# Expert slots of 128 rows, worked in pairs, in a graph layer with a routed feed-forward

### What does this kernel compute?

```python
logits = xt @ Wr + br
probs = softmax(logits); top_p, top_idx = top_k(probs, 2)
weights = top_p / top_p.sum(axis=-1, keepdims=True)
xn = (xt - mu) * rsqrt(var + LN_EPS)
xe = xn[None] * ln_g[:, None] + ln_b[:, None]          # 8 experts
h = gelu(einsum('end,edh->enh', xe, W1) + b1[:, None])  # 256 -> 1024
y = einsum('enh,ehd->end', h, W2) + b2[:, None]         # 1024 -> 256
out = sum over the two chosen experts of weights * y
```

### What does the change do?

A slot block of one expert has 128 rows instead of 256. That gives 56 slots, worked two at a time as 28 blocks of 256 rows; the halves of a block have each their own expert number. In the up pass each half has its own six matmuls of 128 rows per chunk. Gelu and VectorE's split are done once for each half, as scale and bias are the expert's. The down pass, the transposes, the gathers and the scatters keep their shapes per block.

```diff
 PART = 10
 LO_DVE = 3
 OH = 6
-SLOT_ROWS = 256
+SLOT_ROWS = 128
+PAIR = 2 * SLOT_ROWS
 U = 2
 LOW = 64
 XN_SCALE = 1024.0
...
     NCH = NPAD // CH
     ST = (2 * N + E * (SLOT_ROWS - 1)) // SLOT_ROWS
     SC = ST * SLOT_ROWS // P
-    NB = ST // U
+    PT = ST // 2
+    NB = PT // U
     HIGH = NPAD // LOW
     HIGH_POOL = 16
     DUMP = 2 * NPAD
     EW = E * KD * H
     assert KD == 2 and ET * P >= EDGES and FULL == ROWS - 1 and 0 < TAIL <= 4 * P and ROWS <= P
-    assert ST % U == 0 and NPAD % CH == 0 and (LOW + HIGH) * ET <= 4 * EW - 2 * KD * D and NPAD < 2 ** 15
-    assert 2 * LOW == P and SLOT_ROWS == 2 * P
+    assert PT % U == 0 and ST % 2 == 0 and NPAD % CH == 0 and (LOW + HIGH) * ET <= 4 * EW - 2 * KD * D and NPAD < 2 ** 15
+    assert 2 * LOW == P and SLOT_ROWS == P
 
     CB1, CG = 0, E * KH
     CB = CG + E * KD
...
             def turn(b, first):
                 for i in range(U):
                     n = b * U + i
-                    e = act.value_load(exp_i[0:1, ds(n, 1)], min_val=0, max_val=E - 1)
+                    es = [act.value_load(exp_i[0:1, ds(n * 2 + h, 1)], min_val=0, max_val=E - 1) for h in range(2)]
                     act.wait_ge(s_xgT, n + 1)
                     if not first:
                         act.wait_ge(s_h1, (n - 1) * 4)
...
                         if c % 2 == 0:
                             act.wait_ge(s_h1, n * 4 + (c // 2 + 1))
                         if c % 4 == 0 and not (first and i == 0):
-                            act.wait_ge(s_hs, n * 4 + (c // 2 - 2))
-                        act.activation(HF[:, c * SLOT_ROWS:(c + 1) * SLOT_ROWS], PH[:, c * SLOT_ROWS:(c + 1) * SLOT_ROWS],
-                                       ACT.Gelu, bias=params[:, ds(e * KH + c, 1)],
-                                       scale=sc1[:, ds(e, 1)]).then_inc(s_gelu, 1)
+                            act.wait_ge(s_hs, n * 8 + (c - 4))
+                        for h in range(2):
+                            r = slice(c * PAIR + h * SLOT_ROWS, c * PAIR + (h + 1) * SLOT_ROWS)
+                            last = act.activation(HF[:, r], PH[:, r], ACT.Gelu, bias=params[:, ds(es[h] * KH + c, 1)],
+                                                  scale=sc1[:, ds(es[h], 1)])
+                        last.then_inc(s_gelu, 1)
             turn(0, True)
             with act.Fori(1, NB) as b:
                 turn(b, False)
...
                     pe.wait_ge(s_xt, n)
                 for h in range(2):
                     for q in range(4):
-                        last = pe.transpose(P16[:, q * SLOT_ROWS + h * P:q * SLOT_ROWS + (h + 1) * P],
+                        last = pe.transpose(P16[:, q * PAIR + h * P:q * PAIR + (h + 1) * P],
                                             XGr[2 * i + h][:, q * P:(q + 1) * P], ident16[:])
                 last.then_inc(s_xgT, 1)
 
-            def up(n, e, i, first):
+            def up(n, es, i, first):
                 pe.wait_ge(s_xt, n + 1)
                 for c in range(KH):
                     if not first and c % 2 == 0:
                         pe.wait_ge(s_gelu, (n - 1) * KH + (c + 2))
-                    q = 0
-                    for k in range(KD):
-                        for w, v in ((W1hi, 0), (W1hi, 1), (W1lo, 0)):
-                            last = pe.matmul(PH[:, c * SLOT_ROWS:(c + 1) * SLOT_ROWS],
-                                             w[:, ds(e, 1), k, c * P:(c + 1) * P].rearrange("p a h -> p (a h)"),
-                                             XT16[i][:, v, k, :], start=(q == 0), stop=(q == 3 * KD - 1))
-                            q += 1
+                    for h in range(2):
+                        q = 0
+                        for k in range(KD):
+                            for w, v in ((W1hi, 0), (W1hi, 1), (W1lo, 0)):
+                                last = pe.matmul(PH[:, c * PAIR + h * SLOT_ROWS:c * PAIR + (h + 1) * SLOT_ROWS],
+                                                 w[:, ds(es[h], 1), k, c * P:(c + 1) * P].rearrange("p a h -> p (a h)"),
+                                                 XT16[i][:, v, k, h * SLOT_ROWS:(h + 1) * SLOT_ROWS],
+                                                 start=(q == 0), stop=(q == 3 * KD - 1))
+                                q += 1
                     if c % 2 == 1:
                         last.then_inc(s_h1, 1)
 
-            def down(n, e, first):
+            def down(n, es, first):
                 if not first:
                     pe.wait_ge(s_yr, n * 2)
                 for half in range(2):
-                    pe.wait_ge(s_hs, n * 4 + 2 * (half + 1))
+                    pe.wait_ge(s_hs, n * 8 + 4 * (half + 1))
                     for c in range(half * KH // 2, (half + 1) * KH // 2):
                         for hv, w in ((HHI, W2hi), (HHI, W2lo), (HLO, W2hi)):
                             for h in range(2):
-                                last = pe.matmul(PA[h][:, 0:D], hv[:, c * SLOT_ROWS + h * P:c * SLOT_ROWS + (h + 1) * P],
-                                                 w[:, ds(e, 1), c, :].rearrange("p a d -> p (a d)"),
+                                last = pe.matmul(PA[h][:, 0:D], hv[:, c * PAIR + h * P:c * PAIR + (h + 1) * P],
+                                                 w[:, ds(es[h], 1), c, :].rearrange("p a d -> p (a d)"),
                                                  start=(c == 0 and w is W2hi and hv is HHI),
                                                  stop=(c == KH - 1 and hv is HLO))
                     last.then_inc(s_y, 1)
 
-            def expert(n):
-                return pe.value_load(exp_i[0:1, ds(n, 1)], min_val=0, max_val=E - 1)
+            def experts(n):
+                return [pe.value_load(exp_i[0:1, ds(n * 2 + h, 1)], min_val=0, max_val=E - 1) for h in range(2)]
 
             def turn(b, first, last):
-                before = None if first else expert(b * U - 1)
-                es = [expert(b * U + i) for i in range(U)]
+                before = None if first else experts(b * U - 1)
+                es = [experts(b * U + i) for i in range(U)]
                 for i in range(U):
                     n = b * U + i
                     if not (last and i == U - 1):
...
             dve.wait_ge(s_b2, 16)
             dve.wait_ge(s_routed, 1)
 
-            def expert(n):
-                return dve.value_load(exp_i[0:1, ds(n, 1)], min_val=0, max_val=E - 1)
-
-            def result(n, e, b, i, first):
+            def experts(n):
+                return [dve.value_load(exp_i[0:1, ds(n * 2 + h, 1)], min_val=0, max_val=E - 1) for h in range(2)]
+
+            def result(n, es, b, i, first):
                 for h in range(2):
                     j = 2 * i + h
                     if h == 0:
                         dve.wait_ge(s_y, n * 2 + 2)
                     if not first:
                         dve.wait_ge(s_sc[j], b * 16)
-                    dve.scalar_tensor_tensor(out=Y[j], in0=PA[h][:, 0:D], scalar=sc2[:, ds(e, 1)],
-                                             in1=b2bc[:, ds(e, 1), :].rearrange("p a d -> p (a d)"),
+                    dve.scalar_tensor_tensor(out=Y[j], in0=PA[h][:, 0:D], scalar=sc2[:, ds(es[h], 1)],
+                                             in1=b2bc[:, ds(es[h], 1), :].rearrange("p a d -> p (a d)"),
                                              op0=ALU.mult, op1=ALU.add).then_inc(s_yr, 1)
 
-            def split(n, e, half, first):
-                c0, c1 = half * KH // 2 * SLOT_ROWS, (half + 1) * KH // 2 * SLOT_ROWS
+            def quarter(v, half, h):
+                v = v.rearrange("p (c t) -> p c t", t=PAIR)
+                return v[:, half * KH // 2:(half + 1) * KH // 2, h * SLOT_ROWS:(h + 1) * SLOT_ROWS]
+
+            def split(n, es, half, first):
                 dve.wait_ge(s_gelu, n * KH + (half + 1) * KH // 2)
                 if not first:
                     dve.wait_ge(s_y, n * 2 + (half - 1))
-                dve.tensor_scalar(HHI[:, c0:c1], HF[:, c0:c1], shs[:, ds(e, 1)], None, ALU.mult).then_inc(s_hs, 1)
-                dve.wait_ge(s_hs, n * 4 + (2 * half + 1))
-                dve.scalar_tensor_tensor(out=HLO[:, c0:c1], in0=HF[:, c0:c1], scalar=shs[:, ds(e, 1)],
-                                         in1=HHI[:, c0:c1], op0=ALU.mult, op1=ALU.subtract).then_inc(s_hs, 1)
-
-            def step(n, e, before, b, i, first_tile, first_turn):
-
-                split(n, e, 0, first_tile)
+                for h in range(2):
+                    dve.tensor_scalar(quarter(HHI, half, h), quarter(HF, half, h), shs[:, ds(es[h], 1)], None,
+                                      ALU.mult).then_inc(s_hs, 1)
+                for h in range(2):
+                    dve.wait_ge(s_hs, n * 8 + (4 * half + h + 1))
+                    dve.scalar_tensor_tensor(out=quarter(HLO, half, h), in0=quarter(HF, half, h),
+                                             scalar=shs[:, ds(es[h], 1)], in1=quarter(HHI, half, h),
```

(19 more changed lines are left out.)

### What did one profiled run look like?

The page is one execution under the profiler, slowest core; times in us unless marked ns, Lnnn a source line. Parts: engine busy times, 40 slices in busy tenths (PEclk is TensorE's granted clock), DMA queues, the critical chain, the costliest instruction groups (busy, mean ns, idle before and its releaser), DMA issues.

```text
span 1268.3 us, 24440 instructions
## 1 busy us (share of the span) xinstructions
PE 758.3 (60%) x6252; PEld 589.9 (47%) x6253; DVE 649.2 (51%) x1807; ACT 329.2 (26%) x581; POOL 614.2 (48%) x671
## 2 busy tenths in 40 slices
PE   0398655565555323232323848329999999999960
PEld 0396533332233211212212417217888888888850
DVE  2914545555455655555555776743444434434437
ACT  0004511111111000000001675204444444344410
POOL 2500077777777777777777400162433443334320
PEclk9999966667666555555555855559999999999995
DMA  4002554444444444444444142001111111111117
GB/s 131 2 1 71 167 211 136 134 136 135 130 136 133 136 135 134 134 135 133 136 132 127 34 135 78 26 18 33 44 47 41 50 50 41 43 48 48 43 54 275
DMA packets 65965, 121.59 MB, mean 96 GB/s; under 512 B 11111, under 2 KB 42507, under 8 KB 65678
## 3 DMA queue, kind: packets, MB, share of 16 engines
q0 software_dynamic: 26112, 71.34, 18.7%
q1 hardware_dynamic: 39658, 49.82, 11.7%
q10 hardware_dynamic: 164, 0.05, 0.0%
HBM read 99.73 MB, written 21.43 MB: 96 GB/s over the span
## 4 chain that ended last, share of the span: by engine, by line
PE 44%; DMA 26%; DVE 11%; issue 11%; POOL 4%; DVEq 2%; ACT 1%; SPq 1%; POOLq 0%; ACTq 0%
DMA R<-message_table,idx_ring 20%; PE ph L903 13%; PE pa L918 13%; PE ph L701 4%; PE pa L752 2%; PE ph L787 2%; PE ph L752 2%; DVE WALL L995 2%; PE ph L776 2%; POOL R L465 2%; DMA xnT_table<-R 1%; DMA A<-in_src 1%; PE pb L859 1%; PE p L891 1%; POOL R L421 1%
## 5 line engine op out<-in xcount | busy, mean ns | idle before, releaser
L421 POOL DMA_INDIRECT R<-message_table,idx_ring x416 | 411.6, 989 | 233.6 <-issue 208.1
L665 ACT ACTIVATE A<-ph,params,small 128x256 f32<-128x256 f32 x256 | 130.5, 560 | 200.0 <-PE ph L903 131.7
L903 PE MATMUL ph<-A,WALL 128*128 128x256 f16 x1536 | 175.7, 275 | 0.0
L918 PE MATMUL pa<-WALL,A 128*128 x1536 | 172.9, 273 | 1.3 <-DVE R L1410 1.3
L752 PE MATMUL pa<-nst,R 128*128 128x64 f16 x896 | 75.7, 227 | 151.4 <-DMA R<-message_table,idx_ring 74.7
L495 POOL DMA_INDIRECT expert_rows<-R,route x64 | 65.5, 1024 | 206.2 <-DVE R L1410 194.5
L918 PEld LDWEIGHTS pa<-WALL,A 128*128 128x128 f16 x1536 | 150.1, 98 | 19.0 <-issue 1.6
L903 PEld LDWEIGHTS ph<-A,WALL 128*128 x1536 | 150.5, 99 | 18.1
L752 PE MATMUL ph<-nst,R 128*128 128x64 f16 x768 | 66.5, 225 | 151.1 <-DMA R<-message_table,idx_ring 113.3
L1419 DVE TENSOR_SCALAR A<-A,small 128x1024 f16<-128x1024 f32 x64 | 47.9, 748 | 201.9 <-PE pa L918 184.4
L752 PEld LDWEIGHTS pa<-nst,R 128*128 128x128 f16 x896 | 51.3, 114 | 185.0 <-issue 79.0
(11 more groups left out here) (256 smaller groups left out, 995.9 us busy)
## 6 DMA issues: line engine op xcount, KB each, us to landing
S<-in_L_ffn_W SPq DMA_DIRECT2D x16, 1024.0 KB, 5.5
R<-message_table,idx_ring POOLq DMA_INDIRECT x416, 2.7
B<-in_x SPq DMA_DIRECT2D x8, 768.0 KB, 10.7
A<-expert_rows SPq DMA_DIRECT2D x6, 1024.0 KB, 8.4
xnT_table<-R SPq DMA_DIRECT2D x25, 128.0 KB, 2.2
message_table<-R SPq DMA_DIRECT2D x25, 128.0 KB, 1.7
B<-xnT_table SPq DMA_DIRECT2D x1, 3200.0 KB, 11.0
token_table<-R SPq DMA_DIRECT2D x25, 128.0 KB, 1.7
```

The lines of the kernel that those rows point to most:

```text
L421: pool.indirect_dma_start(out=RS[:, j, :].bitcast(F16), out_offset=None, in_=t_dram[:, :], in_offset=bass.IndirectOffsetOnAxis(ap=idx_ring ...
L665: act.activation(HF[:, c * SLOT_ROWS:(c + 1) * SLOT_ROWS], PH[:, c * SLOT_ROWS:(c + 1) * SLOT_ROWS], ACT.Gelu, bias=params[:, ds(e * KH + ...
L903: last = pe.matmul(PH[:, c * SLOT_ROWS:(c + 1) * SLOT_ROWS], w[:, ds(e, 1), k, c * P:(c + 1) * P].rearrange("p a h -> p (a h)"), XT16[i][: ...
L918: last = pe.matmul(PA[h][:, 0:D], hv[:, c * SLOT_ROWS + h * P:c * SLOT_ROWS + (h + 1) * P], w[:, ds(e, 1), c, :].rearrange("p a d -> p (a ...
```

### How long did it take before?

| what | value |
|---|---|
| time, median of 3 runs | 1272.8 us (1271.77 to 1273.54) |
| span of the profiled execution | 1268.3 us |
| TensorE matmuls busy | 758.3 us (60% of the span) |
| VectorE, GpSimd, ScalarE busy | 649.2, 614.2, 329.2 us |
| expert blocks on TensorE, first transpose to last matmul | 851.90 to 1227.17 us |
| up pass (line 903), down pass (line 918) | 1536 matmuls each |
| VectorE's split (lines 1419, 1421), each x64 | 748 and 1284 ns for one |
| share of the chain that ended last: TensorE, transfers, VectorE, issue | 44, 26, 11, 11% |

### What was predicted before the run?

TensorE was taken to set the pace of the expert blocks: 14 turns totalling 336 us instead of 366 us, about 30 us less, plus one or two from routing. Predicted 1242 us, between 1228 and 1275 us.

### Faster or slower?

Change in run time: +5.0%.

The changed kernel takes 1336.92 us (median of 4 runs) against 1272.28 us before (median of 4): a ratio of 1.0505, 95% interval 1.0488 to 1.0522, so 64.6 us slower where 30 us less had been forecast. The profiled execution took 1333.53 us, with a span of 1331.7 us.

What follows compares the result with a forecast made beforehand.

Steps and rivals of the forecast that it cites:

- The 45.8 us for four blocks less: TensorE's expert blocks: removing four of 32 blocks saves 4 x 11.45 = 45.8 us.
- The one or two us forecast besides: Routing, outside the expert blocks: shorter slot lists save one or two us more.
- The pace of the up pass: TensorE's up pass: 96 matmuls at 55 to 57 ns take 5.3 to 5.5 us, 0.1 to 0.3 us more per block.
- The sum: TensorE's expert loop: 14 x (22.89 + 0.4 + 0.7) = 336 us instead of 366 us, about 30 us less.
- The rival that the prediction named: Up pass: issue or weight loads allow only about 80 ns, pass 7.7 us, kernel 1305 us; chance of slower 0.18.
- The gap at the turn: TensorE at the loop's turn: six expert loads instead of three add 0.4 to 1.0 us per turn to 1.0 us.
- The other engines: Off the path: Gelu at most about 0.48 us, ScalarE 8.7 us, VectorE 8.1 us per block, GpSimd's row transfers as before.

### Why was the prediction wrong?

**The main cause.** TensorE's sequencer, which works out register addresses and loads the expert numbers, became the limit. With the experts of TensorE's passes at fixed addresses and nothing loaded at the turn, and with the same matmuls, weight loads and work on the other engines, the changed kernel took 1213.2 us (one run) instead of 1336.9 us. With only the up pass at fixed addresses it took 1273.4 us; with two of the six loads at each turn left out, 1314.2 us.

**The 45.8 us for four blocks less: right.** Without registers on TensorE a block of the new kind took 11.05 us, and the kernel with 28 of them took 57.8 us less than the old one. Of this, 28 x (11.45 - 11.05) = 11 us are, net, the old kernel's idle time at the turn, which this run doesn't have; some 47 us are left for the four blocks. The saving was there and was eaten. The one or two us forecast besides, outside the blocks, fit too: in the profiled executions that part was 1.8 us shorter; what shortened it isn't shown.

**The pace of the up pass: the step that failed.** The prediction took 55 to 57 ns per matmul from the transposes, which have fixed addresses, so 5.3 to 5.5 us for the 96 matmuls of a pass, 0.1 to 0.3 us more per block than before. The array and the weight loads can do this: with the old kernel's up matmuls merely split in two halves, 96 ran in 5.36 us, 55.8 ns each, and the kernel took 1275.3 us. In the changed kernel the pass took 7.7 us in the first block of a turn and 7.2 us in the second. The 7.2 us are no even pace of 75 ns. The sequencer had a lead there, its first register operation coming 1.4 us ahead of the first matmul. The first 38 matmuls started 56 ns apart, on this lead; the other 58 took 5.0 us, 87 ns apart, at the pace of the sequencer. From the trace of the changed kernel: the first 38 matmuls of this pass, whose last matmul starts at 1031.1 us, and the register operations of the pass in the block before (count, duration in ns as min/median/max, first and last start us).

```profile
L908 PE MATMUL ph<-A,WALL x38: 219/219/220, 1024.0 to 1026.1; 128*128 128x128 f16 x38
L908 PEldq FUSED_REGOPS  x64: 46/46/51, 1009.6 to 1017.9; - x64
```

The sum missed a term: 64 register operations per up pass, 8.3 to 8.4 us with the matmuls issued between them, 0.13 us each. Four of them, 0.53 us, come on six matmuls: these took 655 ns before, and need only 335 ns in the change. In the split kernel the four come on twelve matmuls of 670 ns, as both halves share an address. The trace of the kernel before had this price: its 32 operations per up pass take 4.2 us, hidden under 5.24 us of matmuls; twice as many could not be hidden under 5.4 us. What the sequencer does in the 0.13 us, beyond the 46 ns recorded for the operation, isn't shown. The rival that the prediction named, about 80 ns from addresses in registers and 1305 us, had the mechanism and nearly the pace, and was given too small a chance. Of its two readings, issue and weight loads, only issue holds.

The Trainium skill, page "TensorE: Matmul & The Clock Gate", section "Wait — 56ns, not 53.3ns?", gives 55 to 56 ns from start to start for 128 columns at the higher clock; the runs with few or no register operations agree, 55.8 ns. Its section "Back-to-back issue gap" gives about 81 ns for a sustained stream of weight load and matmul at 128 columns; here that stream held 55.8 ns over passes of 96, so it is no limit of the weight load in this kernel.

**The gap at the turn: mis-sized.** The estimate was 0.4 to 1.0 us for three more expert loads; the gap grew from 0.88 to about 3.8 us, by 2.9. A load takes 0.75 to 0.78 us in the sequencer (298 ns of reading, then register operations and a range test), three of them 2.3 us. The estimate read the price of a load off TensorE's idle time. But before, the sequencer ran ahead of the array, so that queued matmuls hid part of the three loads; the idle time was what they didn't hide. In one turn of the kernel before, the three loads took the sequencer from 1036.1 to 1038.2 us, behind the loop's branch, and yet the array idled only 0.9 us. Each added load is exposed in full: leaving out two took 1.6 us off the gap. The remaining 0.6 us or so is lead lost in the up pass: with fixed addresses there, the gap fell from 3.8 to 3.2 us with all six loads in place.

**The low clock after the gap: not foreseen, and without a price here.** The granted clock by stretches of one turn of the changed kernel (us, busy of each engine, PEclk, DMA share, GB/s): the gap, the transposes, and the up pass in three parts.

```profile
1005.60:1009.40 3.80, 0.04 (x1) 0.00 (x0) 2.99 (x6) 0.00 (x0) 1.85 (x2) 0.82 0.09 34
1009.40:1010.30 0.90, 0.85 (x9) 0.88 (x10) 0.00 (x0) 0.00 (x0) 0.56 (x2) 0.50 0.01 0
1010.30:1012.30 2.00, 2.00 (x22) 2.00 (x20) 0.00 (x0) 0.00 (x0) 1.19 (x2) 0.50 0.18 66
1012.30:1014.30 2.00, 2.00 (x21) 2.00 (x20) 0.00 (x0) 1.02 (x3) 0.97 (x2) 0.50 0.47 129
1014.30:1018.20 3.90, 3.88 (x61) 3.64 (x58) 0.00 (x0) 3.23 (x10) 0.00 (x0) 0.93 0.00 1
```

A clock of 0.50 is 1.2 of 2.4 GHz. After the idle 3.8 us the transposes and the first part of the up pass ran at it, and transposes and up pass took 1.01 + 7.72 = 8.73 us instead of 0.45 + 7.19 = 7.64 us in the second block of the turn. These 1.1 us look like the price of the clock, but the first pass also begins with less lead: the sequencer's first register operation came 0.7 us ahead of its first matmul, in the second pass 1.4 us. From the first register operation to the last, the pass at the low clock took 8.3 us and the one at full clock 8.4 us. The run with two of the six loads left out at each turn settles it, as its clock fell behind only 7 of the 13 gaps. Two of its up passes behind a gap of 2.2 us, with the mean clock before the last two columns:

```profile
1001.70:1010.10 8.40, 8.33 (x100) 6.62 (x97) 0.65 (x1) 4.51 (x12) 3.56 (x6) 1.00 0.20 62
1031.40:1039.80 8.40, 8.35 (x100) 7.56 (x97) 0.64 (x1) 4.51 (x12) 3.56 (x6) 0.80 0.19 62
```

The first took 8.43 us, the second 8.42 us. While the sequencer set the pace, the low clock cost nothing that can be seen. Where the array sets the pace it does cost: with fixed addresses in the up pass, the pass behind the gap took 7.0 us at a mean clock of 0.76, and 5.36 us in the two turns in which the clock stayed at 1.00.

The kernel before had 1.00 from 870 to 1228 us, with its idle 0.9 us per turn. The Trainium skill has this pattern in "TensorE: Matmul & The Clock Gate", section "HAM oscillation — how this bites in real kernels": idle time in each round of a loop lets the clock fall, and each round begins slow. The trace of the changed kernel agrees, with a mean clock of 0.50 to 0.81 in the first 5 us of the up pass behind each of its 13 gaps; with gaps of 3.2 and 2.2 us only 11 and 7 of 13 rounds began slow.

**The sum.** Per turn the forecast was 24.0 us; 31.2 us were measured. In one turn of the chain of waits (1009.45 to 1040.65 us) the up passes took 14.9 us where 10.9 were forecast, the gap 3.8 instead of 1.7, the down passes 10.9 instead of 10.5 (they start with no lead now; with fixed addresses in the up pass they took 10.5), the transposes 1.5 instead of 0.9: together 7.1 us, and 99 us over 14 turns, near the 95 us between forecast and result. The sequencer's own rows account for the same turn: register operations of two up passes 8.3 and 8.4 us, of two down passes 4.0 us each, six loads 4.5 us, together 29.2 of the 31.2 us.

**The other engines: right.** One Gelu of 128 columns took 458 ns against the bound of 480, VectorE's split 4.9 us per block against the bound of 8.1. With TensorE freed of registers a Gelu took 494 ns, a little over the bound, and still none of these engines held up TensorE's blocks: it was busy for 298.8 of the 300 us from 870 to 1170 us.

### What carries over to other kernels?

When a matmul is cut into smaller ones whose operands are picked by a register, count the register operations per unit of matmul time, not per matmul: the same four operations, 0.53 us of the sequencer here, that cost nothing beside 655 ns of array time set the pace beside 335 ns. Read their price from the first to the last of a pass, not from the duration recorded for one. Let neighbouring instructions share an address (same expert for both halves) and the cost is gone. An idle time at a loop's turn is what a lead of the sequencer didn't hide, so work added there comes at its full price; read it from the sequencer's own rows, not from the idle time of the array. A low clock beside the limit is not yet a cost: look for two rounds of one run that differ only in the clock.

### What did the runs show of the hardware?

- Loading one small number from SBUF into a register of TensorE's sequencer, with its range test, took 0.75 to 0.78 us, and several are not overlapped.
- An address of a matmul operand that a register picks took 0.13 us of TensorE's sequencer, though its operation is recorded with 46 ns: 32 in 4.2 us before, 64 in 8.3 to 8.4 us in the change, and with four loads at the turn 64 in 8.3 us, at a granted clock of 0.80 as at 1.00.
- 128-column matmuls, each with its own 128x128 f16 weight load, kept 55.8 ns from start to start over 96 in a row, about half of the 109 ns that 256 columns took, so halving the columns cost only 0.12 us in 5.24 us.
- A gap of 2.2 us in each turn brought the clock down in some turns and not in others. With four loads it was 1.00 all through the up pass behind the gap in 6 of 13 turns; in the turn at 1031 us the transposes ran at 1.00, and the up pass behind them at 0.51 and 0.64 for its first 4 us before it came back to 1.00.
